# A graph network on one core: a sum moved to TensorE's accumulator, and rows moved in larger pieces

**Profiler page.** One profiled execution on the slowest core, in us unless ns is written; L12 is line 12 of the kernel. 1 busy time (PEld: TensorE's weight loads), 2 busy tenths in 40 slices (PEclk: granted clock), 3 DMA queues, 4 the chain that ended last, 5 costly groups with the idle time before them and its releaser, 6 DMA issues.

```text
span 1433.3 us, 24600 instructions
## 1 busy us (share of the span) xinstructions
PE 1060.2 (74%) x6431; PEld 821.5 (57%) x6431; DVE 1189.5 (83%) x3896; ACT 772.5 (54%) x2040; POOL 1087.3 (76%) x983
## 2 busy tenths in 40 slices
PE   4877777777877766555554599988888878988874
PEld 3665655655655646555553366666566656666653
DVE  7999999999999999888888798777777777777752
ACT  3999988988898966655655233222222222222211
POOL 7777777777777716777777678888888888888885
PEclk9899999999999976777667699899999999999988
DMA  5788887878887755555554333333333333333332
GB/s 159 222 252 255 254 254 234 249 240 242 247 253 233 227 163 164 180 178 171 179 170 152 99 54 58 55 54 57 54 55 53 52 53 55 53 54 54 50 40 29
DMA packets 182821, 202.76 MB, mean 141 GB/s; under 512 B 25578, under 2 KB 135282, under 8 KB 182682
## 3 DMA queue, kind: packets, MB, share of 16 engines
q1 hardware_dynamic: 124655, 129.62, 28.1%
q0 software_dynamic: 56208, 71.03, 26.0%
q10 hardware_dynamic: 1818, 0.53, 0.2%
HBM read 90.63 MB, written 109.66 MB: 140 GB/s over the span
## 4 chain that ended last, share of the span: by engine, by line
POOL 40%; PE 20%; DVE 14%; issue 14%; DMA 7%; ACT 3%; ACTq 1%; SPq 0%; POOLq 0%; DVEq 0%
POOL out_dram L1208 12%; POOL out_dram L1309 9%; PE bank L1607 7%; POOL XE L1295 5%; DMA XE<-out_dram,gidx 4%; POOL XE L185 4%; POOL XN L185 4%; POOL O L185 3%; POOL R L185 3%; DVE st L550 3%; PE bank L1556 2%; DVE BD L588 2%; PE bank L1560 2%; PE bank L1554 2%; DVE st L555 2%
## 5 line engine op out<-in xcount | busy, mean ns | idle before, releaser
L1208 POOL DMA_INDIRECT out_dram<-BD,BS x196 | 203.1, 1036 | 91.4 <-issue 58.5
L1375 DVE TENSOR_SCALAR BD<-bank,key 128x512 f32<-128x512 f32 x192 | 143.6, 748 | 111.1 <-PE bank L1523 111.1
L1295 POOL DMA_INDIRECT XE<-out_dram,gidx x187 | 186.3, 996 | 59.9 <-issue 48.2
L1155 PE MATMUL bank<-BD 128*128 128x128 f32 x392 | 110.5, 377 | 115.0 <-DVE BD L1026 115.0
L803 ACT ACTIVATE BD<-BD,nmr,rstd 128x128 f32<-128x128 f32 x392 | 171.9, 490 | 42.8 <-DVE nmr L571 42.8
L1607 PEld LDWEIGHTS bank<-XN,BD 128*128 128x128 f32 x1536 | 180.3, 193 | 24.7 <-issue 23.1
L1309 POOL DMA_INDIRECT out_dram<-BS,sx x100 | 157.9, 1579 | 33.4 <-issue 30.8
L1607 PE MATMUL bank<-XN,BD 128*128 128x128 f32 x1536 | 180.6, 276 | 1.2 <-DVE XN L1420 1.2
L877 PE MATMUL bank<-wes,TS 128*128 128x132 f32 x392 | 99.2, 336 | 106.3 <-ACT TS L814 106.0
L1309 POOL DMA_INDIRECT out_dram<-TS,sx x96 | 152.2, 1585 | 31.6 <-issue 29.0
L1155 PEld LDWEIGHTS bank<-BD 128*128 128x128 f32 x392 | 87.2, 274 | 125.6 <-issue 125.6
(11 more groups left out here) (239 smaller groups left out, 2835.5 us busy)
## 6 DMA issues: line engine op xcount, KB each, us to landing
out_dram<-BD SPq DMA_DIRECT2D x96, 512.0 KB, 3.3
BD<-out_dram SPq DMA_DIRECT2D x1152, 0.5 KB
base_rows<-BD SPq DMA_DIRECT2D x49, 256.0 KB, 4.8
BD<-base_rows SPq DMA_DIRECT2D x49, 256.0 KB, 3.5
H<-BD SPq DMA_DIRECT2D x49, 256.0 KB, 3.2
XN<-in_x_dram SPq DMA_DIRECT2D x13, 512.0 KB
BD<-bond_rows SPq DMA_DIRECT2D x49, 128.0 KB, 2.3
bond_rows<-in_edge_attr_dram SPq DMA_DIRECT2D x50, 125.0 KB
```

Of the source, the lines that this page charges most:

```text
L1155: nc.tensor.matmul(ps[6][:, 0:D], DG[u][:, c, :], BS4[u][:, c, :], start=first, stop=final, skip_group_check=True)
L1208: pool.indirect_dma_start(out, bass.IndirectOffsetOnAxis(sidx[:, it * G4 + c:it * G4 + c + 1], 0), RO4[u][:, c, :], None, bounds_check=lim ...
L1295: pool.indirect_dma_start(XS4[u][:, c, :], None, halves, bass.IndirectOffsetOnAxis(gidx[:, j, 0:1], 0), bounds_check=None, oob_is_err=Fals ...
L1375: nc.vector.tensor_scalar(S4[it % 2][:, c * G4 * P:(c + 1) * G4 * P], bK[u % 2][:, :], kc, None, ALU.is_equal)
```

**Timings so far.**

| | before |
|---|---|
| time, median of 3 runs | 1437.86 us |
| time of the profiled execution | 1435.06 us |
| its span | 1433.3 us |
| granted TensorE clock over the span | 0.895 |
| busy TensorE / VectorE / ScalarE / GpSimd | 74% / 83% / 54% / 76% |
| DMA read / written | 90.63 / 109.66 MB |

**Task.**

```python
h = relu(layernorm(x))
z = dot_src[src] + dot_dst[dst]                     # attention logits, 4 heads
prob = softmax over the edges of one dst (leaky(z))
x = x + segment_sum(prob * (h @ W_embed)[src], dst) + h @ W_lin + bias
h = relu(layernorm(x))
m = relu([h[src], h[dst], bond] @ W1 + b1) @ W2 + b2
x = x + h + segment_sum(m * sigmoid(bond @ Wa + ba), src)
```

**Patch.** In the rows stage the buffers `XA` (input rows) and `OT` (output rows) are laid out by halves of an iteration, so that what lies together in DRAM lies together in SBUF: node loads move 2 KB per piece (1 KB before), stores 4 KB (2 KB before), and the base rows 2 KB (512 bytes before), with the normalized target row, which isn't used later, moved beside each base row; `base_rows` is twice as large. In the sums stage VectorE's sum of base row and segmented sum goes: TensorE adds both, by two matmuls with the identity, in a PSUM bank that statistics, ScalarE's normalization and the final sum read. The weighing of an iteration's products moves ahead of the statistics of the iteration before. ScalarE copies the normalized rows into `H` in place of a DMA. VectorE's wait for the stored base rows stands earlier, and ScalarE takes over the wait for a free output buffer.

```diff
-        XA = [t.rearrange("p (g q d) -> p g q d", g=G4, q=4) for t in (Nf, Of, Rw, Xf)]
+        XA = [t.rearrange("p (h q g d) -> p h q g d", h=2, q=4, g=2) for t in (Nf, Of, Rw, Xf)]
...
-        OT = [BD[:, u * 3072:(u + 1) * 3072].rearrange("p (g w) -> p g w", g=G4) for u in range(4)]
+        OT = [BD[:, u * 3072:(u + 1) * 3072].rearrange("p (h r g s d) -> p h r g s d", h=2, r=3, g=2, s=2) for u in range(4)]
...
             def body(it, u, k):
-                sp.wait_ge(sc_h1, it + 1)
-                sp.wait_ge(sc_picked, it + 1)
-                sp.sem_inc(sc_lgo, 1)
-                if upto(it, ITS - 2):
-                    sp.wait_ge(sc_x1, it + 2)
-                else:
-                    sp.wait_ge(sc_tailw, 1)
-                sp.dma_start(H3[:, bass.ds(it * G4, G4), 0:D], RO4[u][:, :, 0:D]).then_inc(st_h[u], 16)
                 if upto(it, ITS - 5):
+                    sp.wait_ge(sc_x1, it + 1)
+                    sp.wait_ge(sc_picked, it + 1)
+                    sp.sem_inc(sc_lgo, 1)
                     load_base(sp, it + 4, u)
...
+            def weigh_rows(it):
+                at = bass.ds(it * G4, G4)
+                h3 = H3[:, at, 0:D].rearrange("p c (h d) -> p c h d", d=HD)
+                return nc.vector.tensor_tensor(h3, h3, Z[:, at, :].unsqueeze(3).to_broadcast([P, G4, HEADS, HD]), ALU.mult)
+
+            def add_rows(it):
+                if it == 0:
+                    rows_stored(dve, 2)
+                dve.wait_ge(sc_h1, it + 1)
+                rows = RO4[it % 4]
+                nc.vector.tensor_tensor(rows[:, :, D:W], psX[it % 2][:, :].rearrange("p (c d) -> p c d", d=D), rows[:, :, 0:D],
+                                        ALU.add).then_inc(sc_rows, 1)
...
-                need(0)
-                mark(nc.vector.tensor_tensor(h3, h3, pv, ALU.mult))
...
-                step(3)
-                if past(k):
-                    dve.wait_ge(sc_done[u], 16 * G4 * k)
-                    dve.wait_ge(st_h[u], 16 * k)
-                dve.wait_ge(ld_b[u], 16 * (k + 1))
...
-                nc.vector.tensor_tensor(RO4[u][:, :, D:W], hv, BS4[u], ALU.add).then_inc(sc_x1, 1)
+                step(3).then_inc(sc_summed, 1)
+                if more:
+                    need(8)
+                    mark(weigh_rows(it + 1))
                 if before:
-                    dve.wait_ge(sc_h1, it)
-                    last4 = RO4[(u + 3) % 4]
-                    nc.vector.tensor_tensor(last4[:, :, D:W], last4[:, :, D:W], last4[:, :, 0:D], ALU.add).then_inc(sc_rows, 1)
+                    add_rows(it - 1)
                 dve.wait_ge(sc_x1, it + 1)
                 for pair in range(2):
-                    last = nc.vector.bn_stats(st[:, par, pair, :], RO4[u][:, 2 * pair:2 * pair + 2, D:W].rearrange("p c d -> p d c"))
+                    two = psX[par][:, 2 * pair * D:2 * (pair + 1) * D]
+                    last = nc.vector.bn_stats(st[:, par, pair, :], two.rearrange("p (c d) -> p d c", c=2))
                 last.then_inc(sc_var, 1)
...
+            def rows_x1(it, u, k):
+                x1 = psX[it % 2]
+                pe.wait_ge(ld_b[u], 16 * (k + 1))
+                if it >= 2:
+                    pe.wait_ge(sc_rows, it - 1)
+                nc.tensor.matmul(x1[:, :].rearrange("p (c d) -> p c d", d=D), ident[:, :], BS4[u], start=True, stop=False, skip_group_check=True)
+                pe.wait_ge(sc_summed, it + 1)
+                nc.tensor.matmul(x1[:, :].rearrange("p (c d) -> p c d", d=D), ident[:, :], H3[:, it * G4:it * G4 + G4, 0:D],
+                                 start=False, stop=True, skip_group_check=True).then_inc(sc_x1, 1)
+
             def body(it, u, k):
+                rows_x1(it, u, k)
                 pe.wait_ge(sc_diag, it + 1)
-                pe.wait_ge(sc_x1, it + 1)
...
+            def keep(it):
+                act.wait_ge(sc_h1, it + 1)
+                act.wait_ge(sc_picked, it + 1)
+                nc.scalar.copy(H3[:, it * G4:it * G4 + G4, 0:D], RO4[it % 4][:, :, 0:D]).then_inc(sc_kept, 1)
...
+                if past(k):
+                    act.wait_ge(sc_done[u], 16 * G4 * k)
                 for c in range(G4):
-                    last = nc.scalar.activation(RO4[u][:, c, 0:D], RO4[u][:, c, D:W], ACT.Relu, bias=nmr[:, par, c:c + 1],
+                    last = nc.scalar.activation(RO4[u][:, c, 0:D], psX[par][:, c * D:(c + 1) * D], ACT.Relu, bias=nmr[:, par, c:c + 1],
                                                 scale=rstd[:, par, c:c + 1])
                 last.then_inc(sc_h1, 1)
+                if it:
+                    keep(it - 1)
```

More of the change, by code:

```diff
@@ L65, in gnn_program @@
     ranked = nc.dram_tensor("ranked_edges", (P * COLS, 2), I32, kind="Internal").ap()
-    spill = nc.dram_tensor("base_rows", (P, COLS * D), F32, kind="Internal").ap()
+    spill = nc.dram_tensor("base_rows", (P, COLS * W), F32, kind="Internal").ap()
     ctx = ExitStack()
@@ L184, in edge_gathers @@
                 for s in range(2):
-                    pool.indirect_dma_start(XA[it % 4][:, c, SRC - s, :], None, x,
+                    pool.indirect_dma_start(XA[it % 4][:, c // 2, SRC - s, c % 2, :], None, x,
                                             bass.IndirectOffsetOnAxis(idx0[:, s, c:c + 1] if first else gidx[:, edge(it, c), s:s + 1], 0),
@@ L189, in load_nodes @@
         def load_nodes(sp, it):
-            sp.dma_start(XA[it % 4][:, :, 0:2, :].rearrange("p g q d -> p g (q d)"),
-                         x[node0(it):node0(it) + NODES_PER_IT, :].rearrange("(p g r) c -> p g (r c)", g=G4, r=2)
+            sp.dma_start(XA[it % 4][:, :, 0:2, :, :].rearrange("p h q g d -> p h (q g d)"),
+                         x[node0(it):node0(it) + NODES_PER_IT, :].rearrange("(p h k) c -> p h (k c)", h=2, k=4)
                          ).then_inc(ld_xn[it % 4], 16)
@@ L438, in gnn_program @@
         s_shift, s_exp = sem("sm_shifted"), sem("sm_exp")
-        BS4 = [BD[:, 4096 + u * 512:4608 + u * 512].rearrange("p (c d) -> p c d", d=D) for u in range(4)]
+        BW4 = [BD[:, 4096 + u * 1024:5120 + u * 1024].rearrange("p (c w) -> p c w", w=W) for u in range(4)]
+        BS4 = [t[:, :, D:W] for t in BW4]
         ld_b = [sem(f"sc_base{u}") for u in range(4)]
         def cols_of(it):
-            return bass.ds(it * G4 * D, G4 * D)
+            return bass.ds(it * G4 * W, G4 * W)
         def load_base(sp, it, u):
-            sp.dma_start(BS4[u].rearrange("p c d -> p (c d)"), spill[:, cols_of(it)]).then_inc(ld_b[u], 16)
-        OT = [BD[:, u * 3072:(u + 1) * 3072].rearrange("p (g w) -> p g w", g=G4) for u in range(4)]
+            sp.dma_start(BW4[u].rearrange("p c w -> p (c w)"), spill[:, cols_of(it)]).then_inc(ld_b[u], 16)
+        OT = [BD[:, u * 3072:(u + 1) * 3072].rearrange("p (h r g s d) -> p h r g s d", h=2, r=3, g=2, s=2) for u in range(4)]
         st_o = [[sem(f"l0_stored{u}{half}") for half in range(2)] for u in range(4)]
@@ L489, in base_rows @@
         def base_rows(u, g):
-            return OT[u][:, g, 0:4 * D].rearrange("p (r s d) -> p r s d", r=2, s=2)[:, :, 1, :]
+            return OT[u][:, g // 2, 0:2, g % 2, 1, :]
         def rows_gpsimd(pool):
@@ L499, in store @@
                 sp.wait_ge(rows_done, 2 * it + half + 1)
-                rows = out[node0(it):node0(it) + NODES_PER_IT, :].rearrange("(p g r) w -> p g (r w)", g=G4, r=2)
+                rows = out[node0(it):node0(it) + NODES_PER_IT, :].rearrange("(p h k) w -> p h (k w)", h=2, k=4)
                 p0 = (NODES_PER_IT * ITS - N) // ROWS if it == ITS - 1 else 0
                 for lo, hi in ((p0, 32), (32, P)) if p0 else ((0, P),):
-                    sp.dma_start(rows[lo:hi, 2 * half:2 * half + 2, :], OT[u][lo:hi, 2 * half:2 * half + 2, 0:4 * D]
+                    sp.dma_start(rows[lo:hi, half, :], OT[u][lo:hi, half, 0:2, :, :, :].rearrange("p r g s d -> p (r g s d)")
                                  ).then_inc(st_o[u][half], 16)
@@ L514, in rows_sync @@
                 if edges(it):
-                    sp.dma_start(spill[:, edge(it, 0) * D:edge(it, G4) * D].rearrange("p (c d) -> p c d", c=G4),
-                                 OT[u][:, :, 5 * D:6 * D]).then_inc(st_b[u], 16)
+                    sp.dma_start(spill[:, edge(it, 0) * W:edge(it, G4) * W].rearrange("p (h m) -> p h m", h=2),
+                                 OT[u][:, :, 2, :, :, :].rearrange("p h g s d -> p h (g s d)")).then_inc(st_b[u], 16)
                 if nodes(it + 4):
@@ L525, in rows_sync @@
                 sp.wait_ge(st_b[u], 16 * (ITS // 4 + (u == (STOP - 1) % 4)))
-            for half in range(2):
-                sp.wait_ge(st_o[1][half], 16 * (ITS // 4))
             for n in range(4):
+                if n % 2 == 0:
+                    for half in range(2):
+                        sp.wait_ge(st_o[1 + n // 2][half], 16 * (ITS // 4))
                 load_base(sp, n, n)
@@ L549, in measure @@
                     q = 2 * (pair % 2)
```

(102 more changed lines are left out.)

**Outcome.** About level: a run takes 0.37% less time than it did.

| | before | after |
|---|---|---|
| time, median of 25 runs each | 1438.21 us | 1433.21 us |
| ratio of after to before | | 0.9963, 95% interval 0.9950 to 0.9975 |
| time of the profiled execution | 1435.06 us | 1435.26 us |
| granted TensorE clock over its span | 0.895 | 0.929 |
| first scatter, last scatter of the sums stage | 541.4, 803.8 us | 545.5, 802.4 us |

The kernel is 0.37% faster, some 5 us. The two profiled executions are of equal length by chance: the sums stage's scatters pass 5.5 us sooner in the one of after, but it started them 4.1 us later and spent 1.6 us more after them. That is a warning against reading so small a difference from two spans.

What follows compares the result with a forecast made beforehand. The prediction took GpSimd's indirect DMAs to bound both touched stages. From 1437.9 us it took 3 us for less scatter friction and added 1 us for statistics waiting on TensorE: 1436 us, 8 times in 10 between 1425 and 1449 us.

Steps and rivals of the forecast that it cites:

- within 0.5%: Whole kernel: the outcome that its time changes by less than 0.5% either way, given a chance of 0.55.
- Both stages are set by GpSimd's stream of indirect DMAs: Rows and sums stages: gathers of 1.28 us and scatters of 1.32 us, each with 0.30 us of issue, set the time.
- The larger pieces only shorten transfers that are waited for little: Rows stage: larger DMA pieces relieve VectorE and ScalarE of no operation; no gain was counted for them.
- VectorE loses nothing that counts: Sums stage: some 34 us of busy time leave VectorE, which already runs ahead of the scatters; no gain counted.
- The scatters' extra over the gathers (1037 against 983 ns, 10.6 us in all) may be friction; 3 us of it go: Sums stage: friction with row traffic or VectorE may lengthen scatters; up to 10.6 us could go, 3 us counted.
- Statistics wait for TensorE before the first scatter, about 1 us: Start of the sums stage: statistics now wait for TensorE before the first scatter, adding about 1 us.
- The strongest way to slower: the clock stays at 0.73 and TensorE needs 6.0 us of an iteration's 5.3: Sums stage: TensorE would add 34 us over 49 iterations, ending at 1471 us; held unlikely, slower by over 0.5% at 0.20.

Runs made afterwards that it cites:

- the last experiment: The kernel after, with the weights of the weighing read from a constant block in PSUM instead of SBUF; ratio to before 0.9928.

**Why the prediction was right, and which term was too small.**

1436 us was predicted, with 1425 to 1449 as the range and "within 0.5%" as the likeliest outcome; 1433.2 was measured, against 1438.2 before. The main cause of the 5 us is that GpSimd's scatters in the sums stage are held less often by VectorE: an indirect DMA that starts while VectorE runs a 512-column operation with both inputs in SBUF begins only about 0.57 us after that operation's start. The change left one such operation per iteration where there were three; the scatters' holds fell from 10.0 to 5.4 us and the stretch from the first scatter to the last from 262.4 to 256.9 us. That it is the place of the inputs was shown by two kernels: the kernel before with one input of each of its two sums read from PSUM had 0.9965 of before's time, and the kernel after with the last such operation's second input in PSUM had no scatter over 1.12 us left. The forecast was made without this mechanism. Its range of 24 us is wide beside a change of 5, and would have held no change at all as well; that the number came out right says little of the account.

- *Both stages are set by GpSimd's stream of indirect DMAs.* Right. In 560 to 680 us GpSimd made 91 scatters before and 91 after, each with 0.30 us of issue before it; VectorE had 7 us less to do there and TensorE 27 us more, and neither shows. In the rows stage the last gather starts at 509.2 us before and at 509.0 after.
- *The larger pieces only shorten transfers that are waited for little.* Right in that they bring no gain: with the new layout alone the kernel ran at 1.0018 of before (0.9999 to 1.0038), and with the new sums stage alone at 0.9967. That they cost nothing isn't shown, as told below.
- *VectorE loses nothing that counts.* This step was wrong. Its time didn't count, but the place of its inputs did: with before's two sums left at their 0.69 us each on VectorE, and one input of each read from PSUM, the kernel already ran at 0.9965, as fast as the whole change. The sum moved to TensorE helps by what VectorE no longer reads from SBUF, through GpSimd.
- *The scatters' extra over the gathers (1037 against 983 ns, 10.6 us in all) may be friction; 3 us of it go.* The right place, and the friction with VectorE was one of the two named. The friction with row traffic, the other, isn't the cause: with only the two inputs moved to PSUM, traffic stayed at 181 GB/s (178 before) and holds fell from 10.0 to 4.0 us. The term was mis-sized: holds fell by 4.6 us, the stretch by 5.5 us. Less the later start of 1.0 us, below, that gives 4.5 of the 5.0 us measured. The trace of before would have allowed a better figure, as its long scatters could be counted beside each operation: 24 over 1.2 us.
- *Statistics wait for TensorE before the first scatter, about 1 us.* Right: from the first weighing to the first scatter it is 9.27 us in the trace of before (532.15 to 541.42) and 10.31 us after (535.24 to 545.55), 1.04 us more; in the trace of after the first statistics wait 1.57 us for the second new matmul.
- *The strongest way to slower: the clock stays at 0.73 and TensorE needs 6.0 us of an iteration's 5.3.* It didn't happen, in the main for the reason given, overlap: in 560 to 680 us TensorE was busy 97.1 us over 91 scatters, or 4.3 us per iteration, with 3.1 us before, not 6.0. With 97 us of 120 busy instead of 70 the granted clock was 0.97, the existing 128-column matmuls fell from 377 to 291 ns in the mean, and VectorE waited for the new sum 3.6 us in the whole stage. The two new matmuls, estimated at 3.0 us per iteration, came to 2.3 (52.4 and 58.9 us busy over 49 iterations). The estimate of the old work, eight matmuls of 377 ns per iteration, counted one of two like groups: the trace of before has another eight of 363 ns, which overlap the first, so that TensorE was busy for 3.1 us in all. The rival's end is also 1472 us by its own terms, 1437.9 + 34, not 1471. The higher clock isn't the gain: the kernel with only the two inputs changed had before's clock (0.887 to 0.910) and the gain.

What stays open: the end of the rows stage. The time from the last gather to the first weighing is 22.9 us in the profiled run of before, 23.0 with the new sums stage alone and 24.3 with only the two inputs changed. With the new layout it is longer in every profile: 26.2 us after, 28.5 with the layout alone, and 26.1 in both kernels made from the one after by moving one input of a VectorE operation. TensorE's granted clock from 510 to 540 us splits in the same way: 0.61 to 0.67 in the first three, 0.50 to 0.51 (the lower level of 1.2 GHz) in the four with the new layout. These are the rows of before and after: the stretch and its length, busy time of TensorE, its weight loads, VectorE, ScalarE and GpSimd, then the clock, the DMA share and GB/s.

```profile
510.00:540.00 30.00, 17.53 (x85) 14.03 (x84) 26.86 (x100) 17.48 (x48) 0.17 (x1) 0.66 0.45 141
```

```profile
510.00:540.00 30.00, 22.06 (x75) 15.26 (x75) 22.81 (x85) 14.36 (x39) 0.00 (x1) 0.50 0.58 205
```

So the larger pieces, which were to cost nothing, go with a start of the sums stage that is some 3 us later. Whether they cause it, and by what, was not tested. The times don't settle it either: the layout alone has 1.0018 (0.9999 to 1.0038), which leaves room for it, but the new sums stage has 0.9967 without the layout and 0.9963 with it, each within some 0.2%.

**What to carry to other kernels.**

Where a stream of GpSimd indirect DMAs sets a stage, look at the spread of their durations, not the mean: a median of 985 and a maximum of 1499 ns point to holds, and the timeline tells behind which operation. Then take one SBUF input from those VectorE operations, by leaving a sum in PSUM or by reading one operand there: the VectorE time need not fall at all. The last such operation, the weighing, would give some 4 us more here (256.9 to 253.0 us of the stretch in one profile each, ratio 0.9928 with an interval that overlaps the change's own), if its weights could be had in PSUM; that was shown only with other numbers as weights.

**What the runs showed of the hardware that was not expected.**

- The hold doesn't depend on how long the scatter itself has waited, only on when it starts. Of 165 scatters in the traces of these kernels that start 0.03 to 0.56 us behind a 512-column operation with two inputs in SBUF, 164 show a distance plus duration of 1.53 to 1.57 us, though that operation is recorded at 0.69 us.
- The 128-column steps of the segmented sum (recorded at 0.35 us) hold less. In after's trace, scatters that start 0.12 to 0.23 us behind one and behind no 512-column operation give about 1.21 us; those at up to 0.09 us take 0.98. These steps leave the 1.5 us of holds in the last experiment, where the longest scatter takes 1.12 us, a hold of 0.14.
- A scatter that starts just before a 512-column operation isn't held by it: at 0.03 us before the weighing, 0.98 to 0.99 us in each of 16 cases in before's trace.
- The collisions aren't a sum over operations. With the last sum's input back in SBUF, 19 scatters were held behind that sum, and 15 fewer behind the weighing.
